# Normalising the attention weights on ScalarE instead of GpSimd in a vision-tower kernel

### What does this kernel compute?

```python
Q = xn[:, None, :, :] * W_qk[None, :, None, :]
attn = jnp.einsum('bhse,bhte->bhst', Q, Q) / math.sqrt(eb)
attn = jnp.where(causal[None, None], attn, -jnp.inf)
attn = jax.nn.softmax(attn, axis=-1)
Vv = xn[:, None, :, :] - avg_wte[None, None, None, :]
out = jnp.einsum('bhst,bhte->bhse', attn, Vv)
N_reg = 1.0 / jnp.arange(1, sb + 1, dtype=jnp.float32)
out = out * N_reg[None, None, :, None]
```

### What does the change do?

The per-head normalisation leaves GpSimd's program. VectorE multiplies the two reciprocals of a head by `nreg` behind the masked maxima of the next head, and ScalarE scales the two parts of P with the product, in place, behind the exponentials of the next head.

```diff
@@ ScalarE, slot s, behind the exponentials of head s-1
+                    a, h = head_at(at, s - 2)
+                    if (main if s >= 2 else prev):
+                        sc.wait_ge(r_ready, heads(a, h))
+                        for half in (0, 1):
+                            cols = slice(R * half, R * half + R * (half + 1))
+                            sc.activation(P[:, h % 4, cols], P[:, h % 4, cols], ACT.Copy,
+                                          scale=rinv[:, h % 4, half:half + 1]).then_inc(n_done, 1)
@@ VectorE, slot s
                     if (main if s >= 2 else prev):
                         ve.wait_ge(exp_done, 2 * heads(a2, h_))
-                        ve.reciprocal(rinv[:, h_ % 4, :], sums[:, h_ % 4, :]).then_inc(r_ready, 1)
+                        ve.reciprocal(rinv[:, h_ % 4, :], sums[:, h_ % 4, :]).then_inc(r_raw, 1)
                     if soft:
                         masked_max(a, h)
+                    if (main if s >= 2 else prev):
+                        ve.wait_ge(r_raw, heads(a2, h_))
+                        ve.tensor_tensor(rinv[:, h_ % 4, :], rinv[:, h_ % 4, :], nreg[:], ALU.mult).then_inc(r_ready, 1)
@@ GpSimd, first in slot s
-                    a, h = head_at(at, s - 2)
-                    if (main if s >= 2 else prev):
-                        wait_first(po, r_ready, heads(a, h))
-                        for half in (0, 1):
-                            cols = slice(R * half, R * half + R * (half + 1))
-                            po.tensor_scalar(P[:, h % 4, cols], P[:, h % 4, cols], rinv[:, h % 4, half:half + 1],
-                                             nreg[:, half:half + 1], ALU.mult, ALU.mult).then_inc(n_done, 1)
```

More of the change, by code:

```diff
@@ L248, in build @@
         exp_done = sem("exp_done")
+        r_raw = sem("r_raw")
         r_ready = sem("r_ready")
```

### Where does the old version spend its time?

How to read it: one execution, slowest core, us unless ns; L and a number is a source line. 1 busy time by engine, 2 the same in 40 slices (tenths; PEclk the granted TensorE clock), 3 DMA queues, 4 the chain that set the end, 5 groups by cost and what they waited for, 6 DMA issues and landing times.

```text
span 3946.7 us, 114125 instructions
## 1 busy us (share of the span) xinstructions
PE 3531.4 (89%) x34976; PEld 2998.7 (76%) x34976; DVE 2914.9 (74%) x10920; ACT 2704.1 (69%) x8224; POOL 2231.8 (57%) x4063
## 2 busy tenths in 40 slices
PE   4489999999999999999999999999979999999994
PEld 2278888888888888888888888889846666666663
DVE  4469999988999999998899898989944444444431
ACT  1158888878888888887788888878735455455542
POOL 0036566665665656665566566656646666566664
PEclk8689999999999999999999999999989999999997
DMA  6682112112121111211212112111023333333334
GB/s 196 221 296 66 45 35 52 35 40 47 35 52 35 42 45 35 52 35 37 49 35 48 39 35 52 35 36 38 16 48 64 60 58 60 58 64 60 61 54 123
DMA packets 209004, 245.99 MB, mean 62 GB/s; under 512 B 37897, under 2 KB 188346, under 8 KB 204666
## 3 DMA queue, kind: packets, MB, share of 16 engines
q1 hardware_dynamic: 155258, 195.48, 17.9%
q0 software_dynamic: 53248, 43.84, 7.7%
HBM read 161.21 MB, written 87.61 MB: 63 GB/s over the span
## 4 chain that ended last, share of the span: by engine, by line
PE 35%; DVE 27%; issue 18%; POOL 11%; ACT 3%; DMA 2%; DVEq 1%; SPq 1%; POOLq 1%; ACTq 0%
POOL SUM L1375 7%; PE banks L650 7%; PE banks L606 5%; PE banks L588 4%; DVE PT L1018 4%; PE banks L542 4%; DVE L L1010 3%; DVE banks L996 3%; PE banks L745 3%; PE banks L614 3%; DVE L L1007 2%; PE banks L634 2%; PE banks L627 2%; DVE OT L1180 2%; DVE nm L996 1%
## 5 line engine op out<-in xcount | busy, mean ns | idle before, releaser
L1288 POOL TENSOR_SCALAR P<-P,rinv,nreg 98x98 f32<-98x98 f32 (+1 forms) x1536 | 806.0, 533 | 782.5 <-DVE rinv L1035 779.2
L1375 POOL DMA_INDIRECT SUM<-stream,desti x320 | 523.0, 1634 | 352.6 <-issue 337.8
L650 PE MATMUL banks<-wo,OT 128*98 128x192 f16 x6912 | 642.7, 248 | 20.3 <-DVE OT L1180 19.8
L852 ACT ACTIVATE P<-banks,nm 98x98 f32<-98x98 f32 (+1 forms) x1536 | 569.0, 376 | 132.7 <-DVE nm L996 129.1
L606 PE MATMUL banks<-XT,L 128*98 128x98 f16 (+1 forms) x7680 | 633.6, 230 | 1.9 <-DVE L L1010 1.9
L833 ACT ACTIVATE L<-xT,q 128x196 f16<-128x196 f32 x1536 | 617.7, 452 | 9.5
L650 PEld LDWEIGHTS banks<-wo,OT 128*98 128x98 f16 x6912 | 586.0, 125 | 40.4 <-DVE OT L1180 34.1
L542 PE MATMUL banks<-zT,w13t 128*128 128x490 f16 x2560 | 575.6, 372 | 19.3 <-DVE w2t L978 11.5
L588 PE MATMUL banks<-wtok,X 96*98 96x192 f32 x2048 | 546.9, 376 | 0.7 <-DVE hbuf L1079 0.7
L1200 DVE TENSOR_TENSOR raw<-banks,raw 128x490 f32<-128x490 f32 x256 | 171.2, 669 | 483.2 <-ACT raw L893 477.0
L606 PEld LDWEIGHTS banks<-XT,L 128*98 128x98 f16 x7680 | 520.0, 126 | 2.9 <-DVE L L1010 2.3
(11 more groups left out here) (194 smaller groups left out, 6576.0 us busy)
## 6 DMA issues: line engine op xcount, KB each, us to landing
X<-x SPq DMA_DIRECT2D x384, 189.0 KB, 3.9
stream<-L_attn_wte SPq DMA_DIRECT2D x28, 1344.0 KB, 8.2
BUF<-empty SPq DMA_DIRECT2D x64, 375.2 KB
rows<-BUF SPq DMA_DIRECT2D x64, 375.2 KB
SUM<-hout SPq DMA_DIRECT2D x64, 147.0 KB
out<-SUM SPq DMA_DIRECT2D x8, 1176.0 KB, 18.0
r<-L_ffn_w SPq DMA_DIRECT2D x64, 96.0 KB
SUM<-stream,desti POOLq DMA_INDIRECT x320, 3.4
```

Of the source, the lines that this page charges most:

```text
L650: mm = pe.matmul(o, OT[:, p, op, k, R * half:R * half + R], wo[:, wp, 3 * q + k, :], start=(q == 0 and half == 0 and k == 0 and (op, wp) = ...
L852: sc.activation(P[:, h % 4, cols], banks[0:R, h % 2, cols], ACT.Exp, bias=nm[:, h % 2, half:half + 1], scale=-1.0, accum_out=sums[:, h % 4 ...
L1288: po.tensor_scalar(P[:, h % 4, cols], P[:, h % 4, cols], rinv[:, h % 4, half:half + 1], nreg[:, half:half + 1], ALU.mult, ALU.mult).then_i ...
L1375: po.indirect_dma_start(SUM, bass.IndirectOffsetOnAxis(ap=desti[:, pc, m, :], axis=0), yout[:, pc, m, :], None, bounds_check=N + CHUNK - 1 ...
```

### What were the times without the change?

| | us |
|---|---|
| median of 3 runs | 3938.65 |
| lowest and highest | 3937.82, 3949.26 |
| the profiled execution, its own time | 3948.49 |
| its span in the profile | 3946.7 |
| TensorE busy in the span | 3531.4 |
| VectorE busy | 2914.9 |
| ScalarE busy | 2704.1 |
| GpSimd busy | 2231.8 |

### What happened to the run time?

The kernel now needs 4.9% more time.

| | before | after |
|---|---|---|
| median, us | 3940.10 (4 runs) | 4136.12 (4 runs) |
| lowest and highest | 3937.82, 3949.26 | 4130.62, 4140.44 |
| ratio | | 1.0488, 95% interval 1.0466 to 1.0511 |
| span of the profiled execution | 3946.7 | 4128.8 |

The account below looks back on a forecast made before the run. ScalarE was to set the pace: 3.58 us of work per head, at 96 to 97% busy a 3.71 us head, 0.28 us more, times 768 heads 215 us. Forecast 4150 us, between 4060 and 4240 us.

Parts of the forecast that it names:

- ScalarE's time in the two copies of P: Attention heads: two scaled copies of P add 0.73 us of ScalarE work per head, making ScalarE set the pace.
- ScalarE becomes the busiest engine: Middle stage: ScalarE, at 3.58 us per head against VectorE's 3.29 us, becomes the engine that sets the pace.
- That its work outgrows the old head: Per head, ScalarE's work rises from 2.85 to 3.58 us, above the present 3.43 us; never idle, that costs 115 us.
- What the pair of copies costs: ScalarE's copies of P: 0.40 us wide, from half an L833 pair, plus 0.33 us for 98 columns, 0.73 us per head.
- How full ScalarE gets: Attention heads: ScalarE, in order between two others, is 96 to 97% busy, so a head takes 3.71 us.
- No relief from GpSimd's silence: ScalarE's pair of copies at L833 took 0.82 us while GpSimd ran and 0.80 us while not, so no relief.
- The way to a faster kernel: Copies cost 0.54 us per head, shorter handover removes TensorE waits: head 3.38 us, kernel 3900 us; chance 0.04 of over 0.3% faster.

### Why was the prediction right, and which of its terms were off?

The kernel before took 3940.1 us and the kernel after 4136.1 us; 4150 us were forecast, from 4060 to 4240 us.

**The main cause is as forecast: ScalarE's time in the two copies of P.** Two copies of the same sizes, from constants into a spare tile that nobody reads, put into the kernel before with GpSimd's normalisation left in place, took 4135.6 us against 3950.2 us; a second time 4132.6 us against 3942.3 us. The other half of the change alone, VectorE's product with GpSimd applying it in its old form, took 3940.5 us against 3942.3 us. The copies with the product left out took 4142.3 us. So it is neither the handover of P and its factor nor the product: it is that ScalarE is occupied, and that others wait for its older work meanwhile. VectorE's wait for ScalarE's copy of the attention output rose from 39.8 to 94.7 us in the window from 1000 to 2200 us, and TensorE's for VectorE behind it from 7.2 to 51.0 us. At most about 31 us of the loss can have come by way of the TensorE clock, an estimate from the granted clock of 0.961 against 0.967 and the two spans.

**ScalarE becomes the busiest engine: right. That its work outgrows the old head: wrong.** In the window its busy share rose from 82.5% to 92.3%, VectorE fell from 91% to 84%, TensorE from 94% to 91%, and a head took 3.68 us instead of 3.43 us; 3.71 us were forecast. But the prediction had ScalarE at 3.58 us of work, 0.15 us over the old head, and took 115 us of the loss from that alone. ScalarE's work was 3.40 us, still under the 3.43 us. So none of the loss is ScalarE's running over. But for the clock's part, it comes of engines that wait for each other's work in a fixed order. Over the whole execution ScalarE has 24% of the chain that ended last, VectorE 22% and TensorE 20%: they set the pace together.

**What the pair of copies costs: mis-sized, 0.73 us forecast, 0.57 us measured.** What failed was to take the cost of one copy as half of a pair's 0.80 to 0.82 us. That stretch has the last one's tail in it. Two operations of 0.452 us each that end after 0.81 us overlap by 0.09 us, so the second starts 0.36 us after the first. In the kernel after, the narrow and the wide copy last 374 and 453 ns; in a run with four idle copies of these sizes they took 0.26 and 0.35 us from start to start. ScalarE's busy time per head grew by 0.57 us for the pair. The Trainium skill, on the page "ScalarE: Activation LUTs", section "What ACT_TABLE_LOAD costs", says that back-to-back activations overlap by about 93 ns; this trace agrees, with 0.09 us in the pair, and about 0.1 us between the four idle copies.

**How full ScalarE gets: mis-sized the other way, 96 to 97% forecast, 92.3% measured.** ScalarE still waited for VectorE's maxima and TensorE's transposes, 35 us each in 1200 us. At 96.5% the true work of 3.40 us would have given a head of 3.52 us, and a loss of 70 us. The forecast landed so near since a pair 0.16 us too dear met an idle gap 0.15 us too small. That the two cancelled was luck: with the price alone put right the forecast would have been about 4010 us, outside its range. With the 98-column idle copy alone ScalarE was 87.6% busy, with four copies 96.4%, so the share that is reached depends on the load and can't be put in as a constant.

**"No relief from GpSimd's silence": wrong for VectorE, with no gain in time seen.** The prediction looked at ScalarE's copies alone, which took 0.80 us without GpSimd and 0.82 us with it. VectorE's two operations on L, which read two tiles of SBUF, fell from 473 and 519 ns to 417 and 423 ns, 0.15 us per head, as much as the product costs (0.155 us). So VectorE's load stayed at 3.11 us per head instead of the 3.29 us forecast. The Trainium skill, on the page "SBUF — State Buffer", section "Who interferes with whom", says that a VectorE instruction with two SBUF inputs contends with a GpSimd instruction that reads SBUF; by that rule these operations are open to it, and the trace agrees. What the relief is worth was not isolated. With ScalarE's copies of P and no product VectorE had 3.01 us of work per head and the kernel took 4142.3 us; with two idle copies, no product and GpSimd working as before, VectorE had 3.10 us and the kernel took 4135.6 us. No gain is seen, but the granted clock in the window was 0.95 in the first and 0.98 in the second, which could hide one.

**The way to a faster kernel did not open.** It wanted copies of 0.54 us. They were nearly that cheap, at 0.57 us, but the narrow idle copy, 0.25 us of added ScalarE work, already cost 55 us. It also wanted waits of TensorE removed by a shorter handover; TensorE's transposes had waited for GpSimd's P only 7.4 us in the 1200 us before.

### What carries over to other kernels?

An engine that is 82% busy inside a loop of in-order lists doesn't have 18% to give away: here the first 0.25 us of added work lengthened the head by 0.36 us per us, the next 0.32 us by 0.53, and a further 0.57 us by 0.76, where a lower TensorE clock (0.95 against 0.98) may have added to it. Before work is moved to an engine that seems to have room, add work of the same size, read by nobody, to that engine; that one run told here what the whole change costs. Read an operation's cost from start to start in a full stretch, not from its duration and not as half of a merged pair.

### What was not expected of the hardware?

GpSimd's scaling of a 98x196 and a 98x98 float32 tile took 801 and 576 ns with one multiplication and 583 and 470 ns with two, the second by ones. With the product on VectorE and this as the only difference, the kernel took 4089.7 us and 3940.5 us. In the slower one TensorE stood still for 2 us in each image, waiting for GpSimd's copy of xn, and its granted clock, at times below the full 2.4 GHz level, averaged 0.96 in the window, against 1.00 in the other. How much of the 149 us between the two is the clock and how much the wait was not separated; over the whole execution the clock was 0.949 and 0.971, which allows for at most about 94 us, an estimate (0.051 of 4087.8 us less 0.029 of 3944.5 us).

VectorE's scaling of a 98x192 float32 tile from SBUF to SBUF took 757 ns in the kernel after and 373 ns before. In after it falls together with GpSimd's work on the next image. The timeline of after shows the two side by side:

```profile
1493.23 1.44 DVE L1070 TENSOR_SCALAR xf<-h,mv,pw 98x192 f32<-98x192 f32 x2
1493.29 0.28 POOL L1321 COPY xn<-xn 98x128 f32<-98x128 f32 x1
...
1493.55 1.00 POOL L1323 TENSOR_TENSOR V<-xn,avg 98x384 f32<-98x384 f32 x1
```

The two operations of VectorE took 0.46 and 1.05 us, and the second ended just behind GpSimd's 1.00 us; before the change VectorE's scaling met GpSimd's scaling of P instead and was not slowed. But falling together is not enough. With the change's copies and no product the same three met as well, only with GpSimd's copy of xn starting 0.11 us behind VectorE's start and not 0.06 us:

```profile
1042.43 0.66 DVE L1066 TENSOR_SCALAR xf<-h,mv,pw 98x192 f32<-98x192 f32 x2
1042.54 0.41 POOL L1317 COPY xn<-xn 98x128 f32<-98x128 f32 x1
1042.92 1.02 POOL L1319 TENSOR_TENSOR V<-xn,avg 98x384 f32<-98x384 f32 x1
```

There VectorE's operations took 373 ns each, and GpSimd's copy took 0.41 us instead of 0.28 us. So which of the two is held up seems to turn on a few hundredths of a microsecond between their starts. That is read from these lines, and no run isolated it.
